# One block for all three stages of a language-model tower on Trainium2: statistics spread, gathers in a row, two stages overlapped

### What does this kernel compute?

```python
def reference(x, ...):                      # x: (16, 128) token ids below 4096
    h = tok(x)        # gelu(emb[x] @ W1[k] + b1[k]) @ W2[k] + b2[k], k = x // 512, 8 codebooks, 512 wide
    h = h + attn(layernorm(h))              # 16 query heads, 4 key/value heads of 32, rotary, causal, @ Wo + bo
    h = h + ffn(layernorm(h))               # silu(x @ Wg.T) * (x @ Wu.T), RMS norm, @ Wp.T; Wg, Wu, Wp ternary by groups of 64
    return h                                # (16, 128, 512) float32
```

### Which lines change?

All three stages are put into one block; the waits that the meeting of all engines gave are replaced by semaphores. At the end of the first stage the last table row is computed before the last ternary product, and TensorE runs 36 dummy products. The constants of attention are loaded and built in the first stage. All sixteen gathers are issued in a row, in ten groups. The statistics of blocks 4 to 15 are spread over the start and steps 0 to 4, for which steps 0 to 5 are written out. The first rotary product moves from GpSimd to VectorE. In the last attention step the first feed-forward block of four is normalised, transposed and rounded between the pieces of the last output; the last step's denominators go to a free bank, and the output statistics are finished in two parts.

```diff
+GROUPS = (0, 1, 2, 4, 5, 6, 8, 10, 12, 14, 16)
...
+        block = ctx.enter_context(nc.Block())
...
+            token_table_phase(nc, block=block, **high, **shared)
+            last = attention_phase(nc, block=block, **high, **shared)
+        feed_forward_phase(nc, block=block, signal=signal, last=last, **shared)
```

First stage, GpSimd, after the constants that it now builds here (SyncE loads the others, `load_constants()` at `s == 11`):

```diff
+            pool.wait_ge(ids_in, 16)
+            for s in table_out:
+                pool.wait_ge(s, 16 * CB)
+            pool.wait_ge(row_mm, RB * CB)
+            for i in range(len(gathered)):
+                for n in range(GROUPS[i], GROUPS[i + 1]):
+                    if n == 12:
+                        pool.wait_ge(q_sign_done, NT)
+                    nc.gpsimd.indirect_dma_start(
+                        out=h[:, n], out_offset=None, in_=table,
+                        in_offset=bass.IndirectOffsetOnAxis(ap=ids[:, n:n + 1], axis=0)).then_inc(gathered[i], 16)
```

VectorE:

```diff
-                ternary(s)
-                row(c, j + 1)
-                if s + 1 < NT:
+                ternary_value(s)
+                if s == NT - 1:
+                    row(c, j + 1)
+                    ternary_out(s)
+                else:
+                    ternary_out(s)
+                    row(c, j + 1)
                     ternary_scale(s + 1)
```

TensorE:

```diff
             transpose_weights(NT - 1)
+            pe.wait_ge(row_done, RB * CB)
+            keep_busy(18)
```

Attention, the steps and the banks of the last one:

```diff
+        FILL = NB // 2 - 2
+        def steps(eng, step):
+            for n in range(FILL):
+                step(n, n % 2)
+            with eng.Fori(FILL // 2, NB // 2 - 1) as i2:
+                for b in range(2):
+                    step(i2 * 2 + b, b)
+            for n in range(NB - 2, NB):
+                step(n, n % 2)
...
+        def den_bank(n):
+            return ps_s[:, 2, 0] if is_last(n) else ps_den[:, 0]
+        def spread_bank(n):
+            return ps_s[:, 3] if is_last(n) else ps_den[:]
```

ScalarE:

```diff
-                if isinstance(n, int) and n == 1:
-                    deviations(4, NB, 4)
+                if is_at(n, 1):
+                    deviations(4, 8, 4)
+                elif is_at(n, FILL - 1):
+                    deviations(8, NB, 5)
...
+                if is_last(n):
+                    output_deviations(0, 4, 1)
```

VectorE:

```diff
-                if isinstance(n, int) and n < 2:
-                    statistics(4 + 8 * n, 8 + 8 * n)
-                    if n == 1:
-                        add_epsilon(4, NB)
...
-                if is_first(n):
-                    statistics(8, 12)
...
+                if is_first(n):
+                    statistics(7, 8)
+                    add_epsilon(4, 8)
+                elif isinstance(n, int) and n < FILL - 1:
+                    statistics(6 + 2 * n, 8 + 2 * n)
+                    if n == FILL - 2:
+                        add_epsilon(8, NB)
...
+                if is_at(n, NB - 2):
+                    output_moments(0, 4)
-                if not is_first(n):
+                if not is_first(n) and not is_last(n):
                     residual(n - 1)
```

Feed-forward, SyncE, ahead of the loads of the projection weights:

```diff
+            sp.wait_ge(h_done, NB // 2)
```

ScalarE:

```diff
-            for t in range(TB):
+            round_x(0, 0)
+            last["store_scale"](NB - 1)
+            for half in range(2):
+                last["round_output"](NB - 1, half)
+            for t in range(1, TB):
                 round_x(0, t)
+            last["output_deviations"](4, NB, 2)
```

VectorE:

```diff
+            dve.wait_ge(h_rstd_done, 1)
+            for t in range(2):
+                norm(0, t)
+            last["residual"](NB - 2)
+            last["invert"](NB - 1)
+            for t in range(2, TB):
+                norm(0, t)
+            split_x(0, 0)
+            for half in range(2):
+                last["output"](NB - 1, half)
+            for half in range(2):
+                last["split_output"](NB - 1, half)
+            for t in range(1, TB):
                 split_x(0, t)
+            last["output_statistics"](NB - 2)
+            last["residual"](NB - 1)
+            last["output_statistics"](NB - 1)
+            last["output_moments"](4, NB)
+            last["output_inverse"](4, NB, 2)
```

TensorE:

```diff
+            last["values"](NB - 1, (NB - 1) % 2)
+            transpose_x(0, 0)
+            last["spread_inverse"](NB - 1)
+            for t in range(1, TB):
+                transpose_x(0, t)
+            for r in range(4):
+                last["output_product"](NB - 1, r)
```

More of the change, by code:

```diff
@@ L32, in wait @@
     eng.wait_ge(sem, value)
[L35 to L43, removed]
 def lm_tower(nc, x_ids, emb, W1, b1, W2, b2, Wq, bq, Wk, bk, Wv, bv, Wo, bo, w_gu, w_proj, out):
@@ L108, in lm_tower, with token_table_phase @@
                         wo_lo=split.enter_context(nc.sbuf_tensor("wo_lo", [P, REP, D], F32R)))
[L109 to L115, removed]
+            low = lambda name, shape, dt=F32: split.enter_context(nc.sbuf_tensor(name, shape, dt))
+            high.update(bqkv=low("bqkv", [P, D + 2 * KV]), bo_bc=low("bo_bc", [P, D]), rope=low("rope", [P, 2, HD]),
+                        ones=low("ones", [P, T], BF16), den_ones=low("den_ones", [P, REP, HD]),
+                        spread=low("spread", [P, REP, NG, HD]), nm_s=low("nm_s", [P, REP, NG, HD], BF16),
+                        const_in=signal("const_in"), consts=signal("consts"),
+                        gathered=[signal(f"gathered{i}") for i in range(len(GROUPS) - 1)],
+                        row_done=signal("row_done"), q_tr=signal("q_tr"), q_stored=signal("q_stored"),
+                        wqkv_lo_done=signal("wqkv_lo_done"), wo_lo_done=signal("wo_lo_done"), signal=signal)
+            token_table_phase(nc, block=block, **high, **shared)
+            last = attention_phase(nc, block=block, **high, **shared)
+        feed_forward_phase(nc, block=block, signal=signal, last=last, **shared)
+def token_table_phase(nc, block, signal, x_ids, ids, emb, W1, b1, W2, b2, w_gu, Wq, Wk, Wv, Wo, table, ident, identb, w_gu_t, h,
+                      bq, bk, bv, bo, rope_dram, bqkv, bo_bc, rope, ones, den_ones, spread, nm_s, const_in, consts, gathered,
+                      row_done, q_tr, q_stored, wqkv_lo_done, wo_lo_done,
+                      wqkv_raw, wo_raw, wqkv_hi, wqkv_lo, wo_hi, wo_lo, mask_s, mask_t, NB, T, V, E, CB, D, VC, KD, RB, H2, KV, HD, NG, REP, **_):
     ROWG = 32
+    COPIES = HD // REP
     QW = 2 * D
@@ L282, in _ @@
                 pool.wait_ge(mask_step, 2 * g + 2)
+            nc.gpsimd.memset(ones[:], 1.0)
+            nc.gpsimd.memset(den_ones[:], 0.0)
+            nc.gpsimd.memset(spread[:], 0.0)
+            nc.gpsimd.memset(nm_s[:], 0.0).then_inc(consts, 1)
+            pool.wait_ge(consts, 1)
+            for r in range(REP):
+                nc.gpsimd.memset(den_ones[:, r, r * COPIES:(r + 1) * COPIES], 1.0)
+            nc.gpsimd.affine_select(out=spread[:], in_=spread[:], compare_op=ALU.not_equal, fill=1.0, base=0,
+                                    pattern=[[-COPIES, REP], [-HD, NG], [0, HD]], channel_multiplier=1).then_inc(consts, 1)
             for c in range(2, CB):
                 spread_embedding(c)
+            pool.wait_ge(ids_in, 16)
[9 more added lines that the diff above has]
+                        in_offset=bass.IndirectOffsetOnAxis(ap=ids[:, n:n + 1], axis=0)).then_inc(gathered[i], 16)
         @block.scalar
@@ L372, in ternary_scale, with ternary_value @@
                 nc.vector.tensor_scalar(q_scale[:, u % 2], q_sum[:], 1.0 / GROUP, SCALE_MIN, ALU.mult, ALU.max).then_inc(q_scale_done, 1)
-            def ternary(u):
+            def ternary_value(u):
                 dve.wait_ge(q_full_done, u + 1)
@@ L571, in angle @@
             return rope[:, i].unsqueeze(1).to_broadcast([P, (c1 - c0) // HD, HD])
[L573 to L580, removed]
         @block.gpsimd
         def _(pool):
[L584 to L600, removed]
             def rotate_cos(n):
@@ L615, in step @@
                     rotate_cos(n + 1)
-            gather(range(2, 3))
             pool.wait_ge(const_in, 16 * 5)
-            rotate_cos(0)
-            gather(range(3, len(gathered)))
-            pairs(pool, NB, step)
+            table_end(pool)
+            steps(pool, step)
         @block.scalar
@@ L660, in norm @@
                 act.wait_ge(xt_mm, n)
-                if isinstance(n, int) and n in (2, 4):
-                    act.wait_ge(shift_done, n // 2)
+                for first, count in ((2, 1), (4, 2), (8, 3)):
+                    if is_at(n, first):
+                        act.wait_ge(shift_done, count)
                 nc.scalar.activation(xn[:], h[:, n], ACT.Identity, bias=shift1[:, bass.ds(n, 1)],
@@ L685, in _ @@
             deviations(1, 2, 2)
+            deviations(2, 4, 3)
             project_x(1)
-            deviations(2, 4, 3)
             store_qkt(0)
[L689 to L694, removed]
+            steps(act, step)
+            handed.update(store_scale=store_scale, round_output=round_output, output_deviations=output_deviations)
         @block.vector
```

(82 more changed lines are left out.)

128 lines of the change are left out of this document (67 added, 61 removed).

### What does the profiler show before the change?

One profiled execution on the slowest core, in us unless ns is written; L12 is line 12 of the kernel. 1 busy time (PEld: TensorE's weight loads), 2 busy tenths in 40 slices (PEclk: granted clock), 3 DMA queues, 4 the chain that ended last, 5 costly groups with the idle time before them and its releaser, 6 DMA issues. The chain is left out here.

```text
span 771.9 us, 13535 instructions
## 1 busy us (share of the span) xinstructions
PE 715.1 (93%) x4643; PEld 389.3 (50%) x4653; DVE 498.2 (65%) x891; ACT 369.5 (48%) x532; POOL 152.2 (20%) x144
## 2 busy tenths in 40 slices
PE   8999999365899999999877999999999999999997
PEld 4444444153666766666554444444544445444443
DVE  1767778578678878787736888787235533554651
ACT  4576667313453443435235676675146621776320
POOL 4000000352112111121100333144003320233000
PEclk9999999877999999999979999999999999999999
DMA  8478875341000000000001111000000001000011
GB/s 257 158 216 271 242 212 185 131 114 52 1 1 0 1 0 0 0 0 0 1 1 55 56 55 55 1 1 0 28 28 0 0 14 42 0 0 0 1 55 54
DMA packets 25762, 44.15 MB, mean 57 GB/s; under 512 B 5216, under 2 KB 7040, under 8 KB 25728
## 3 DMA queue, kind: packets, MB, share of 16 engines
q1 hardware_dynamic: 24448, 39.52, 16.2%
q0 software_dynamic: 1280, 4.20, 1.8%
HBM read 31.12 MB, written 12.58 MB: 57 GB/s over the span
## 5 line engine op out<-in xcount | busy, mean ns | idle before, releaser
L445 PE MATMUL p_row<-h,act_t 128*128 128x512 f32 x256 | 116.2, 603 | 0.0
L1172 POOL TENSOR_TENSOR wqkv_raw<-wqkv_raw 128x512 f32<-128x512 f32 x56 | 76.1, 1358 | 124.4 <-ACT wqkv_raw L1236 124.4
L1484 PE MATMUL ps_gate<-x_hi,w_gu_t 128*128 128x512 f16 x256 | 97.0, 379 | 2.6 <-DVE x_lo L1267 2.6
L1484 PE MATMUL ps_up<-x_hi,w_gu_t 128*128 128x512 f16 x256 | 97.0, 379 | 0.0
L1484 PE MATMUL ps_up<-x_lo,w_gu_t 128*128 128x512 f16 x256 | 97.0, 379 | 0.0
L1484 PE MATMUL ps_gate<-x_lo,w_gu_t 128*128 128x512 f16 x256 | 97.0, 379 | 0.0
L1346 DVE TENSOR_TENSOR hid<-ps_up,wqkv_raw 128x512 f32<-128x512 f32 (+1 forms) x64 | 44.2, 690 | 69.4 <-PE ps_up L1484 35.0
L445 PEld LDWEIGHTS p_row<-h,act_t 128*128 128x128 f32 x256 | 47.5, 193 | 52.0 <-issue 52.0
L1236 ACT ACTIVATE wqkv_raw<-hid 128x512 f32<-128x512 f32 (+1 forms) x64 | 40.3, 629 | 42.2 <-DVE hid L1346 41.8
L652 ACT COPY scale<-ps_den 128x512 f32<-128x512 f32 x16 | 9.4, 587 | 92.4 <-PE ps_den L993 92.4
L1202 ACT CAST hn_hi<-hn_f 128x512 f32 (+1 forms) x64 | 39.3, 616 | 25.8 <-DVE hn_f L1274 22.1
(11 more groups left out here) (198 smaller groups left out, 1394.5 us busy)
## 6 DMA issues: line engine op xcount, KB each, us to landing
h<-in_L_ffn_w_gate_up_dram SPq DMA_DIRECT2D x16, 512.0 KB, 6.5
token_table<-h SPq DMA_DIRECT2D x32, 256.0 KB, 3.6
h<-in_L_tok_W_dram SPq DMA_DIRECT2D x7, 1024.0 KB, 8.2
qp_raw<-in_L_ffn_w_proj_dram SPq DMA_DIRECT2D x8, 512.0 KB, 3.5
out_dram<-wo_raw SPq DMA_DIRECT2D x16, 256.0 KB, 2.0
b_bc<-in_L_tok_b_dram SPq DMA_DIRECT2D x8, 256.0 KB, 6.2
h<-in_L_tok_W_dram SPq DMA_DIRECT2D x4, 256.0 KB, 3.7
wqkv_raw<-in_L_attn_Wq_dram SPq DMA_DIRECT2D x1, 1024.0 KB, 7.5
```

The source lines that it names most:

```text
L445: last = nc.tensor.matmul(p_row[:, j % 2], act_t[:, c % 2, m, j * P:(j + 1) * P], w2[:, c % 2, m], start=(m == 0), stop=(m == KD - 1))
L1172: nc.gpsimd.tensor_tensor(acc, acc, sq[:, b], ALU.add).then_inc(acc_done, 1)
L1484: last = nc.tensor.matmul(bank[:, b], w_gu_t[:, k, bass.ds(col, P)], x[:, m % 2, k], start=(k == 0 and x is x2_hi), stop=(k == KD - 1 and ...
```

### What were the times without the change?

| what | value |
|---|---|
| median of 3 runs | 770.59 us (768.7 to 773.84) |
| profiled execution: own time, span | 773.72 us, 771.9 us |
| TensorE busy, of the span | 715.1 us (93%) |
| VectorE, ScalarE, GpSimd busy | 498.2, 369.5, 152.2 us |
| 144 to 206 us: TensorE busy, mean granted clock | 35.61 of 62.00 us, 0.75 |
| 206 to 380 us: TensorE busy, mean granted clock | 171.02 of 174.00 us, 1.00 |
| 380 to 413 us: TensorE busy, mean granted clock | 22.09 of 33.00 us, 0.79 |
| one gather on GpSimd, from start to the next start | 1.25 us |

### Faster or slower?

| | before | after |
|---|---|---|
| median | 770.68 us (768.7 to 773.84, 4 runs) | 749.12 us (748.98 to 749.18, 4 runs) |
| profiled execution: own time, span | 773.72 us, 771.9 us | 749.18 us, 747.4 us |
| TensorE busy | 715.1 us (93%) | 713.3 us (95%) |

What follows compares the result with a forecast made beforehand. TensorE was taken to bound the kernel except where two stages meet. The terms 3.5 + 1.5 - 1 + 6 + 7.5 + 2 - 1 gave 18.5 us, discounted to 16.5 us: 754 us, range 746 to 763 us.

Steps and rivals of the forecast that it cites:

- the discount: Whole kernel: the summed gain of 18.5 us was lowered to 16.5 us, which gave 754 us.
- 7.5 us for the overlap: Last attention step: normalising, transposing and rounding four blocks moves into idle time, and the gate product follows at once; 7.5 us.
- 2 us for bank and clock: Second meeting of stages: the separate denominator bank and a better clock give another 2 us.
- The cost of 1 us: Second meeting: late statistics and an additional table load in front of the first chunk cost 1 us back.
- 6 us of an excess of 9.1 us: Attention steps 0 and 1, 17.3 and 18.8 us against a later mean of 13.5 us: 6 us comes back.
- eight statistics that leave these steps: Steps 0 and 1: eight statistics leave, steps 2 to 4 having VectorE slack for two blocks each; part of the 6 us.
- The gather's term: First meeting: gather starts about 2.5 us earlier and lands somewhat sooner without five constant loads beside it; 3.5 us.
- 1.5 us for dummies: First meeting: dummy products shorten the idle time after which the clock stood low (0.75); 1.5 us.
- 1 us for more VectorE work: Ahead of attention step 0: more VectorE work costs 1 us back.
- The way to a slower kernel: Both fills: loaded VectorE delays attention's chain, while longer written-out code starves engines at each step; ending near 779 us.

### Why was the prediction right?

The forecast of 754 us was 5 us too slow. The way and the mechanism were right: the gain lies where TensorE idled or ran at a low clock, around the two changes of stage. The sizes came out well in part by luck. Added up by the traces, the gains are 26.2 us where the forecast had 20.5 us, and the costs 5.0 us where it had 2 us, one of them, in step 5, not foreseen: 21.2 us net where its sum was 18.5 us, which it then discounted to 16.5 us without a reason. So 2.7 us of the miss are errors that partly cancelled, and 2 us are the discount.

**Main cause.** The kernel became faster because the stretches around the stage changes became shorter, by work moved into TensorE idle time, by a higher clock there and by less waiting. The largest piece is the second change of stage. From the maxima of the last attention step (VectorE's first instruction of its softmax) to the first gate product, before took 31.59 us and after 18.48 us. With the normalisation, transposes and splits put back behind the last attention output, this stretch took 26.89 us; and with the clock then held at 1.00 by 17 dummy products, 24.34 us. So 5.86 us is work moved into idle time and 2.55 us the clock that busy TensorE keeps. This change of stage gives 10.75 us net (13.11 - 2.36) of the 20.31 us that before takes longer from the last table row to the end; steps 0 and 1 give 6.72 us, the first change of stage 4.08 us, and step 5 takes 1.25 us back.

**Second change of stage: 7.5 us for the overlap, 2 us for bank and clock, 1 us cost.** The overlap alone measured 8.41 us, its cost 2.36 us. The term of 2 us was the one most mis-sized: 4.70 us stayed when the overlap was taken out, and no run took this apart. The traces of before and of that run show where it lies, with every event counted from the last maxima. The twelve output products of block 14 start 1.13 us sooner; 0.92 us of this comes from the reciprocal of the softmax denominators, which before stood behind the splitting of the maxima and now stands ahead of it. These twelve then take 2.63 us and not 4.59 us from the first start to the last, since most of them ran at 0.63 us each and now at about 0.39 us. The denominators of block 15 follow 0.95 us closer, since they have a bank of their own. The transposes follow the last output product after 2.35 us and not 3.12 us, without the meeting of the engines. So bank and clock, which the term named, are 2.9 us, and order and meeting, which it did not, 1.9 us. Two rows of the timeline of before, the spreading of the reciprocals and the first output product behind it:

```profile
385.11 1.16 PE L993 MATMUL ps_den<-rden,spread 128*128 128x128 f32 x8 [2.07 <-DVE rden L800]
...
389.25 0.80 PE L1000 MATMUL ps_den<-wo_hi,o_hi 128*128 128x512 f32 x1
```

The cost of 1 us measured 2.36 us. In after, ScalarE takes the square root of the last twelve blocks' variances when the feed-forward layer already runs:

```profile
388.52 0.21 ACT L656 ACTIVATE h_std<-h_mean 128x12 f32<-128x12 f32 x1 [3.09 <-DVE h_mean L850]
...
388.75 1.28 ACT L1267 ACT_TABLE_LOAD   x1
...
390.04 0.60 ACT L1267 ACTIVATE wqkv_raw<-ps_gate 128x512 f32<-128x512 f32 x1
```

The gate sums of the first chunk were ready at 387.6 us; their Silu started at 390.04 us, behind another table load. Most of this delay is absorbed: the first transposes of projection weights come 16.42 us after the first gate product, and before 15.75 us, so 0.67 us are left. Then the clock adds the rest. The transposes and one of the gate products behind them in after, and the transposes in before:

```profile
402.14 0.62 PE L1514 MATMUL ps_x<-identb,qp_val 128*128 128x128 bf16 x8 [2.44 <-DVE qp_val L1375]
...
405.36 0.63 PE L1549 MATMUL ps_gate<-x_lo,w_gu_t 128*128 128x512 f16 x1
```

```profile
428.32 0.62 PE L1454 MATMUL ps_x<-identb,qp_val 128*128 128x128 bf16 x8 [1.76 <-DVE qp_val L1328]
```

TensorE stood still for 2.44 us, the granted clock was 0.64 in the 3 us behind it (402 to 405 us), and the next nine products take 3.62 us and not 1.94 us. Before it stood still for 1.76 us, and the clock stayed at 1.00. In the three variants with the feed-forward work put back behind the last attention output, the stretch from the first gate product to the fifth chunk's `hid` takes 19.85 to 19.86 us, as before. They have the second table load too, but the root comes 1.0 us behind the start of the first gate product (401.96 and 400.97 us in one of them), here 2.8 us (388.52 and 385.72 us). So the late root, and not the table load by itself, goes with the cost; no run moved the root alone.

**Steps 0 and 1: 6 us of an excess of 9.1 us.** Measured were 6.72 us. Packing the statistics again cost 4.0 us there, and issuing half of the gathers late 3.4 us; the forecast named both, and the two are not a sum, since together they are more than the whole. (It counted eight statistics that leave these steps; twelve became three, so nine left.) What it did not have is that each group of square roots costs: in step 5 the root of the last eight blocks sets ScalarE to another table, and the exponentials wait for the way back (after's timeline):

```profile
240.88 1.28 ACT L676 ACT_TABLE_LOAD   x1
...
242.17 1.94 ACT L676 ACTIVATE p<-ps_s 128x1024 f32<-128x1024 f32 x2
...
244.16 0.51 PE L1048 MATMUL ps_den<-wo_hi,o_hi 128*128 128x512 f32 x1 [1.03 <-ACT p L676]
```

TensorE waits 1.03 us, and step 5 takes 14.78 us (maxima at 231.11 and 245.89 us) in place of 13.53 us. With one root for all twelve blocks in step 1, the steps from 2 up to the maxima of step 15 take 175.44 us again. The Trainium skill ("ScalarE: Activation LUTs", "What ACT_TABLE_LOAD costs") gives 1283 ns for the load, which the 1.28 us rows agree with; it adds a drain of about 1380 ns, which isn't seen here: the exponential starts at 242.17, right behind the load.

**First change of stage: 3.5 us for the earlier gather, 1.5 us for dummies, 1 us cost.** The gather's term measured 3.6 us, but its parts were the wrong way round. The forecast had the gather start about 2.5 us earlier and its rows land about 1 us sooner. The start came 1.1 us earlier: 0.9 us by the order of the last table row (3.15 us behind the row before it and not 4.06 us), and 0.16 us by the fall of the meeting (the gather starts 4.09 us after the last row and not 4.25 us, since the store of that row has to land first in both). The rows were used 3.77 us after the gather's start and not 6.34 us, 2.57 us sooner. The five constant loads, which before were issued from 145.93 to 147.74 us beside the gather, are the likely reason; no run put them back, so this is not shown.

The dummy products are worth 2.77 us and not 1.5 us: so much longer it took without the 36 of them from the first statistics to the first maxima, with the clock of the first projections at 0.72. Since this stretch became only 1.35 us shorter, other things in it cost 1.42 us, and the forecast had 1 us for more VectorE work. Of that work the three statistics cost nothing: without them the stretch took 15.02 us, with them 15.06 us. The trace shows instead a table load that the meeting of the engines used to hide. VectorE waits 1.63 us for the first root in after's timeline, and waited 0.27 us before:

```profile
147.27 1.28 ACT L652 ACT_TABLE_LOAD   x1 [5.31 <-DVE mean L742]
...
148.80 0.16 DVE L746 RECIPROCAL rstd<-std 128x1 f32<-128x1 f32 x1 [1.63 <-ACT std L652]
```

Before, ScalarE loaded the table at 145.94 us, seven microseconds ahead of the first statistics. The difference of 1.36 us has the size of the cost; no run moved this load.

**The way to a slower kernel** was VectorE delaying attention's own chain and longer code starving the engines. Only the table loads came near to it; steps 2 to 4, now written out, take 13.53 to 13.54 us each, as those in the loop do.

### What carries over to other kernels?

Look at what each engine does in the first and the last steps of a pipelined stage: these steps can cost a third more than the steady ones, and the next stage's first work fits into the last step's gaps, as far as buffers allow. Idle TensorE time can cost twice, once as idle and once as a lower clock on what follows (in the feed-forward stage an idle time of 2.44 us did, one of 1.76 us did not); filler products help only if they end before the real product is ready, so measure one of them first. Before counting on an earlier start, look at what the first instruction waits for behind the meeting: here the store of the last row set the gather's start with or without it. Spreading small work evenly is not free where each piece switches ScalarE's table.

### What was not expected of the hardware?

- Filler can be slower than a low clock: 46 dummy products of 0.22 us each in the gaps made the stretch 2.90 us longer (26.89 to 29.79 us), 17 made it 2.55 us shorter.
- The first products of the kernel run at either of two paces, and no edit decides which: TensorE's first eight products of the token network (`p_hid`) took 2.09 or 1.14 us, with the granted clock at 1.00 in the windows of both traces (before and after, 7 to 16 us), and the last table row varied by 3.9 us (138.06 to 141.93 us) over seven kernels with the same code up to that row. Of the stretches behind it, those with equal code repeat to 0.13 us, apart from steps 0 and 1, which varied by 1.0 us; so stages are better compared than whole times.
